# A graph-attention lookup: five columns on TensorE in every other batch, a transposed lookup table, and first-layer matmuls spread over the columns

**Trace summary.** One profiled execution on the slowest core, in us unless ns is written; L12 is line 12 of the kernel. 1 busy time (PEld: TensorE's weight loads), 2 busy tenths in 40 slices (PEclk: granted clock), 3 DMA queues, 4 the chain that ended last, 5 costly groups with the idle time before them and its releaser, 6 DMA issues.

```text
span 3030.0 us, 49660 instructions
## 1 busy us (share of the span) xinstructions
PE 2119.9 (70%) x17296; PEld 1821.6 (60%) x17296; DVE 2368.1 (78%) x5790; ACT 871.5 (29%) x1547; POOL 1973.3 (65%) x1973
## 2 busy tenths in 40 slices
PE   0567674168887888878887888878887888878000
PEld 0456563157776777767776777767776777767000
DVE  9899999967777777777777777776777777776577
ACT  0455553022222222232222222222222322222132
POOL 5533330177777777777777777777777777773574
PEclk9967765579999999999998899989999899988555
DMA  3211111111122222221222222221122211221333
GB/s 86 57 26 28 27 27 33 43 42 45 45 48 52 50 45 48 50 52 45 44 47 51 51 44 47 50 53 45 44 47 51 51 44 47 48 53 29 103 113 89
DMA packets 172196, 151.38 MB, mean 50 GB/s; under 512 B 88720, under 2 KB 151104, under 8 KB 170720
## 3 DMA queue, kind: packets, MB, share of 16 engines
q1 hardware_dynamic: 93216, 109.06, 11.8%
q0 software_dynamic: 61536, 37.39, 8.2%
q10 hardware_dynamic: 17392, 4.35, 0.6%
HBM read 94.85 MB, written 55.80 MB: 50 GB/s over the span
## 4 chain that ended last, share of the span: by engine, by line
DVE 54%; PE 20%; issue 11%; ACT 7%; POOL 5%; DVEq 1%; DMA 1%; SPq 1%; ACTq 0%; POOLq 0%
PE ps_sort L807 13%; DVE key_b L1234 8%; DVE key_b L1071 5%; DVE key_a L1071 5%; DVE shared L1309 5%; PE ps_att L820 4%; POOL spare L712 4%; DVE work L1215 4%; DVE shared L1228 3%; DVE add L1296 3%; ACT L976 3%; DVE run L1301 2%; DVE decay L1293 2%; ACT ex L965 1%; DVE ad L1277 1%
## 5 line engine op out<-in xcount | busy, mean ns | idle before, releaser
L691 POOL DMA_INDIRECT key_b<-node_table,src_i x1664 | 1635.7, 983 | 528.1 <-issue 494.5
L807 PE MATMUL ps_sort<-piece,work 128*128 128x256 bf16 x12288 | 1454.3, 278 | 16.8 <-DVE work L1215 16.8
L807 PEld LDWEIGHTS ps_sort<-piece,work 128*128 128x128 bf16 x12288 | 1228.8, 101 | 204.2 <-issue 34.6
L1228 DVE TENSOR_TENSOR shared<-ps_sort,low_mask 128x512 f32<-128x512 f32 x256 | 164.9, 686 | 456.1 <-PE ps_sort L807 453.9
L820 PE MATMUL ps_att<-big,w_s 128*128 (+1 forms) x512 | 198.6, 527 | 358.1 <-ACT hid L976 358.1
L965 ACT ACTIVATE ex<-expo 128x136 f32<-128x136 f32 x128 | 40.5, 316 | 1243.7 <-DVE expo L1289 1243.7
L820 PEld LDWEIGHTS ps_att<-big,w_s 128*128 128x128 f32 x512 | 118.8, 257 | 391.6 <-ACT hid L976 376.1
L1309 DVE TENSOR_TENSOR shared<-iota,shared 128x1024 bf16<-128x1024 bf16 x512 | 321.2, 685 | 0.0
L669 POOL DMA_INDIRECT shared<-vocabulary_rows,ids x128 | 152.9, 1194 | 236.9 <-DVE X L1132 185.5
L1234 DVE TENSOR_REDUCE key_b<-shared 128x64 f32<-128x1024 f32 x128 | 240.5, 1879 | 4.4
L1215 DVE TENSOR_SCALAR work<-near_code 128x512 bf16<-128x512 bf16 x1024 | 228.8, 294 | 0.0
(11 more groups left out here) (255 smaller groups left out, 2245.6 us busy)
## 6 DMA issues: line engine op xcount, KB each, us to landing
spare<-row_codes SPq DMA_DIRECT2D x128, 256.0 KB, 3.5
key_b<-node_table,src_i POOLq DMA_INDIRECT x1664
slot_rows<-orow SPq DMA_DIRECT2D x128, 204.0 KB, 1.9
expert_rows<-y_out SPq DMA_DIRECT2D x64, 256.0 KB
big<-expert_rows SPq DMA_DIRECT2D x8, 2048.0 KB, 7.8
vocabulary_rows<-big SPq DMA_DIRECT2D x4, 1088.0 KB
result<-shared ACTq DMA_DIRECT2D x8, 512.0 KB, 5.6
shared<-vocabulary_rows,ids POOLq DMA_INDIRECT x128, 2.6
```

What stands on the lines that cost most here:

```text
L691: pool.indirect_dma_start(grow[:, i % GROW, c, :], None, table, bass.IndirectOffsetOnAxis(ap=gidx[:, i * CH + c:i * CH + c + 1], axis=0)). ...
L807: m = pe.matmul(ps_own[s][:, c, :], onehot[:, s, l, c * P:(c + 1) * P], piece[:, k, l * L2:(l + 1) * L2, :].rearrange("p l f -> p (l f)"), ...
L1228: m = V.tensor_tensor(chosen[:, c:c + 2, :, :], ps_own[s][:, c:c + 2, :].rearrange("p c (l f) -> p c l f", l=L2), low_mask[:, c:c + 2, :]. ...
```

**Starting point.**

| | before |
|---|---|
| median of the timed runs | 3033.33 us |
| the profiled execution | 3031.74 us, span 3030.0 us |
| granted TensorE clock, mean | 0.846 |
| TensorE matmul busy | 2119.9 us (70%) |
| VectorE busy | 2368.1 us (78%) |
| GpSimd busy | 1973.3 us (65%) |
| ScalarE busy | 871.5 us (29%) |
| 1300 to 2500 us: TensorE, VectorE, GpSimd busy | 998.17, 904.19, 904.42 us of 1200 |
| 1300 to 2500 us: granted clock | 0.91 |

**Computes.**

```python
h = take(W.T, x)                    # 16,384 tokens, 64 features, vocabulary 4360
h = h + attn(layernorm(h))          # sigmoid attention inside each of 64 sequences of 256
# graph attention over 262,144 edges and 16,384 self loops: 4 heads x 4 experts
z = layernorm(h);  g = z @ W_gat                      # a node's 16 values
e = leaky_relu(a_src[src] + a_dst[dst])               # one value for each head and edge
ee = exp(e - segment_max(e, dst));  alpha = ee / segment_sum(ee, dst)
agg = segment_sum(g[src] * alpha, dst) + b_gat
scores = layernorm(agg).mean(over heads)              # top 2 of 4 experts, softmax
h = h + sum_e gate[e] * (gelu(z @ W1[e] + b1[e]) @ W2[e] + b2[e])
```

**Change tried.** OWNS = (5, 4): with `s` = 0 TensorE looks up five columns and GpSimd gathers twelve rows, with `s` = 1 four and thirteen. The fifth column's PSUM lies in the second half of the bank that also holds one of the two hidden buffers. The pieces of the table are stored as (high part, feature, low part) in place of (high part, low part, feature), so that the product in PSUM and `chosen` have the low part innermost and the reduction reads contiguous elements. The hidden matmuls stand behind columns 0 and 2 in place of 0 and 1. The code row, the one-hots and the masks follow the number of columns, some tiles share memory, and the pieces are converted head by head.

```diff
-    OWN, L1, L2 = 4, 8, 16
+    OWN, OWNS, L1, L2 = 5, (5, 4), 8, 16
...
-        chosen = shared[:, 6144:7168].rearrange("p (c l f) -> p c l f", c=OWN, l=L2)
+        chosen = shared[:, 6144:6144 + OWN * L2 * HE].rearrange("p (c f l) -> p c f l", c=OWN, l=L2)
...
-        piece = sb("piece", [P, PIECES, P, HE], BF16)
+        piece = sb("piece", [P, PIECES, L1, HE, L2], BF16)
...
+        ps_fifth = ps_att[0][:, 2 * P:4 * P]
         ps_hid = [ps_att[m][:, 0:2 * P] for m in range(2)]
...
+        def of_head(v, k, h):
+
+            if k is not None:
+                return v[:, k, :, h * EX:(h + 1) * EX, :].rearrange("p l e n -> p l n e")
+            return v[:, :, h, :].rearrange("p (l n) e -> p l n e", l=L1)
...
-                for c in range(OWN, CH):
+                for c in range(OWNS[i % 2], CH):
                     pool.indirect_dma_start(grow[:, i % GROW, c, :], None, table,
...
-                        m = pe.matmul(ps_own[s][:, c, :], onehot[:, s, l, c * P:(c + 1) * P],
-                                      piece[:, k, l * L2:(l + 1) * L2, :].rearrange("p l f -> p (l f)"),
+                        m = pe.matmul(ps_own[s][:, c, :] if c < 4 else ps_fifth, onehot[s][:, l, c * P:(c + 1) * P],
+                                      piece[:, k, l, :, :].rearrange("p f l -> p (f l)"),
...
-                        for c in range(OWN):
+                        for c in range(OWNS[1 - s]):
                             if more:
                                 m = own_column(1 - s, c)
-                            if s == 0 and c < 2:
-                                hidden(j, h, 2 * c)
-                                hidden(j, h, 2 * c + 1)
+                            if s == 0 and c == 0:
+                                pe.wait_ge(own_read, n + 3)
+                            if s == 0 and c % 2 == 0:
+                                hidden(j, h, c)
+                                hidden(j, h, c + 1)
                             if s == 1 and c < 2:
                                 expert(j, h, c)
...
-            act.activation(of_node(0), tab_h, ACT.Copy).then_inc(piece_ready, 1)
-            for k in range(1, PIECES):
-                act.wait_ge(rest_ready, k)
-                act.activation(of_node(k), rest, ACT.Copy).then_inc(piece_ready, 1)
+            for k in range(PIECES):
+                if k >= 1:
+                    act.wait_ge(rest_ready, k)
+                for h in range(HD):
+                    m = act.activation(of_head(piece, k, h), of_head(rest if k else tab_h, None, h), ACT.Copy)
+                m.then_inc(piece_ready, 1)
...
-                    m = V.tensor_scalar(onehot[:, s, l, :], near_code[:, s, :], float(l), None, ALU.is_equal)
+                    m = V.tensor_scalar(onehot[s][:, l, :], near_code[:, s, 0:OWNS[s] * P], float(l), None, ALU.is_equal)
...
-                for c in range(0, OWN, 2):
-                    m = V.tensor_tensor(chosen[:, c:c + 2, :, :],
-                                        ps_own[s][:, c:c + 2, :].rearrange("p c (l f) -> p c l f", l=L2),
-                                        low_mask[:, c:c + 2, :].unsqueeze(3).broadcast_to([P, 2, L2, HE]), ALU.mult)
+                for c in range(0, C, 2):
+                    w = min(2, C - c)
+                    found = ps_own[s][:, c:c + 2, :] if c < 4 else ps_fifth.unsqueeze(1)
+                    m = V.tensor_tensor(chosen[:, c:c + w, :, :], found.rearrange("p c (f l) -> p c f l", l=L2),
+                                        low_mask[:, c:c + w, :].unsqueeze(2).broadcast_to([P, w, HE, L2]), ALU.mult)
                 m.then_inc(own_read, 1)
...
-                chain.step(V.tensor_reduce(h_of, chosen.rearrange("p c l (h e) -> p c h e l", h=HD), AX.X, ALU.add))
+                chain.step(V.tensor_reduce(h_of, chosen[:, 0:C, :, :].rearrange("p c (h e) l -> p c h e l", h=HD), AX.X,
+                                           ALU.add))
```

More of the change, by code:

```diff
@@ L149, in build @@
         key_b = sb("key_b", [P, LANE])
-        work = sb("work", [P, 4096])
+        work = sb("work", [P, 4608])
         upper = work[:, 0:HALF]
@@ L159, in build @@
         top_half = work[:, 3712:3712 + P // 2]
-        onehot = work[:, :].bitcast(BF16).rearrange("p (s l e) -> p s l e", s=2, l=L1)
+        onehot = [work[:, a:b].bitcast(BF16).rearrange("p (l e) -> p l e", l=L1)
+                  for a, b in ((0, L1 * OWNS[0] * P // 2), (L1 * OWNS[0] * P // 2, L1 * (OWNS[0] + OWNS[1]) * P // 2))]
         shared = sb("shared", [P, 8192])
@@ L177, in build @@
         rest = shared[:, 4096:6144].rearrange("p (n h e) -> p n h e", h=HD, e=EX)
-        chosen = shared[:, 6144:7168].rearrange("p (c l f) -> p c l f", c=OWN, l=L2)
-        weighed = shared[:, 7168:7168 + OWN * 2 * HE].rearrange("p (c n f) -> p c n f", c=OWN, n=2)
-        code_f = shared[:, 2560:2560 + OWN * P].rearrange("p (c i) -> p c i", c=OWN)
-        code_i = shared[:, 3072:3072 + OWN * P].bitcast(I32).rearrange("p (c i) -> p c i", c=OWN)
+        chosen = shared[:, 6144:6144 + OWN * L2 * HE].rearrange("p (c f l) -> p c f l", c=OWN, l=L2)
+        weighed = shared[:, 7424:7424 + OWN * 2 * HE].rearrange("p (c n f) -> p c n f", c=OWN, n=2)
+        code_f = shared[:, 2176:2176 + OWN * P].rearrange("p (c i) -> p c i", c=OWN)
+        code_i = shared[:, 2816:2816 + OWN * P].bitcast(I32).rearrange("p (c i) -> p c i", c=OWN)
         gated = shared[:, 0:16 * EX * D].rearrange("p (k e d) -> p k e d", k=16, e=EX)
@@ L193, in build @@
         tabt = sb("tabt", [P, 2, 4, TAB_W])
-        hist = sb("hist", [P, P])
-        incl = sb("incl", [P, P])
+        hist = work[:, 0:P]
+        incl = work[:, P:2 * P]
         rowsum = sb("rowsum", [P, 1])
         rowoff = sb("rowoff", [P, 1])
-        end = sb("end", [P, P])
+        end = work[:, 2 * P:3 * P]
         endT = sb("endT", [P, NB + 32], U32)
@@ L231, in build @@
         lane_sum = sb("lane_sum", [P, 3, SUM_W])
-        laneT = sb("laneT", [SUM_W, 3, P])
-        lneg = sb("lneg", [SUM_W, P])
+        laneT = work[0:SUM_W, 3 * P:6 * P].rearrange("p (n l) -> p n l", n=3)
+        lneg = work[0:SUM_W, 6 * P:7 * P]
         lmax = sb("lmax", [SUM_W, P + 1])
-        lexp = sb("lexp", [SUM_W, 2, P])
+        lexp = work[0:SUM_W, 7 * P:9 * P].rearrange("p (n l) -> p n l", n=2)
         lsum = sb("lsum", [SUM_W, P + 1])
@@ L251, in build @@
         code_row = spare[:, 0:2 * OWN * P].rearrange("p (s e) -> p s e", s=2)
-        code_own = spare[:, 1024:1024 + OWN * P]
+        code_own = shared[:, 3456:3456 + OWN * P]
         trow = spare[:, 0:2 * TB * ROW_W].rearrange("p (s k f) -> p s k f", s=2, k=TB)
@@ L269, in build @@
         ps_value = ps_att[0]
-        ps_own = [ps_sort[:, m * 1024:(m + 1) * 1024].rearrange("p (c f) -> p c f", c=OWN) for m in range(2)]
+        ps_own = [ps_sort[:, m * 1024:(m + 1) * 1024].rearrange("p (c f) -> p c f", c=4) for m in range(2)]
+        ps_fifth = ps_att[0][:, 2 * P:4 * P]
         ps_hid = [ps_att[m][:, 0:2 * P] for m in range(2)]
@@ L549, in code_load @@
             def code_load(n, s):
-                sp.dma_start(code_row[:, s, :], codes[bass.ds(n, 1), :].broadcast_to([P, OWN * P])).then_inc(code_in[s], 16)
+                sp.dma_start(code_row[:, s, 0:OWNS[s] * P], codes[bass.ds(n, 1), 0:OWNS[s] * P].broadcast_to([P, OWNS[s] * P])
+                             ).then_inc(code_in[s], 16)
             for n in range(2):
@@ L795, in _ @@
             for c in range(OWN):
-                m = pe.transpose(ps_norm[:, c * P:(c + 1) * P], code_f[:, c, :], ident_f[:, :])
+                m = pe.transpose(ps_norm[:, c * P:(c + 1) * P] if c < 4 else ps_att[0][:, 0:P], code_f[:, c, :],
+                                 ident_f[:, :])
             m.then_inc(code_mm, 1)
@@ L813, in _ @@
             pe.wait_ge(onehot_ready, 1)
-            for c in range(OWN):
+            for c in range(OWNS[0]):
                 m = own_column(0, c)
@@ L932, in _ @@
             act.wait_ge(table_back, 16)
-            of_node = lambda k: piece[:, k, :, :].rearrange("p n (h e) -> p n h e", h=HD)
-            act.activation(of_node(0), tab_h, ACT.Copy).then_inc(piece_ready, 1)
-            for k in range(1, PIECES):
-                act.wait_ge(rest_ready, k)
-                act.activation(of_node(k), rest, ACT.Copy).then_inc(piece_ready, 1)
+            for k in range(PIECES):
[4 more added lines that the diff above has]
+                m.then_inc(piece_ready, 1)
             act.wait_ge(ffn_in, 16 * 3)
@@ L945, in _ @@
             act.wait_ge(code_mm, 1)
-            act.activation(code_own, ps_norm[:, :], ACT.Copy).then_inc(code_kept, 1)
+            act.activation(code_own[:, 0:4 * P], ps_norm[:, :], ACT.Copy)
+            act.activation(code_own[:, 4 * P:OWN * P], ps_att[0][:, 0:P], ACT.Copy).then_inc(code_kept, 1)
             def near(s, landed):
                 act.wait_ge(code_in[s], landed)
-                act.activation(near_code[:, s, :], code_row[:, s, :], ACT.Identity, bias=high_off[:, 0:1]
```

(32 more changed lines are left out.)

**After the run.** New time over old: 0.9923, so faster.

| | before | after |
|---|---|---|
| median of the timed runs | 3033.6 us | 3010.72 us (3008.18 to 3011.7) |
| ratio to before, 95% interval | 1 | 0.9923 (0.9906 to 0.994) |
| profiled span | 3030.0 us | 3009.6 us |
| first lookup's multiply to the last one | 631.0 to 2802.5, 2171.5 us | 647.6 to 2782.1, 2134.5 us |
| granted clock, 1300 to 2500 us | 0.91 | 0.96 |

The change makes the kernel 22.9 us faster, 0.8%. The main loop is 37.0 us shorter, and it begins 16.6 us later; the two nearly make up the difference of the spans, 20.4 us.

A forecast was written before the change was run, and what follows sets the result against it. The prediction took one closed chain, 34.14 us a pair through TensorE, VectorE and ScalarE, as the bound; 0.44 us less a pair, times 64 about 28 us, less 2 us for preparation, gave 3033 - 26 = 3007 us (2970 to 3027).

The forecast's parts named there:

- A closed chain sets a pair: Pair of batches: one closed chain sets its 34.14 us; moving the last two hidden matmuls takes one column, 3.04 us, off.
- The fifth column falls where VectorE sets the pace by a hair: First half of a pair: TensorE then sets it, at about 15.8 us, 2.5 us more than before.
- The saved gather counts little: GpSimd: 32.0 us for 25 gathers in place of 33.3 us for 26, near the limit but not the limit.
- The second half takes 17.9 us: Pair's half with TensorE's wait for the Gelu: about 17.9 us in place of 20.93 us.
- The contiguous reduction takes about 1.4 us for five columns: Lookup's reduction on VectorE: about 1.4 us for five columns, 1.88 us for four before; extra multiply and wider operations offset it.
- The preparation costs some 2 us: Before the main loop: an allowance of some 2 us for the longer preparation.
- A pair saves 0.44 us, 28 us in all: Main loop: a pair takes 33.7 us, 0.44 us less, times 64 about 28 us.
- The way to slower: TensorE, busier, loses clock; first-half columns stretch from 2.70 to 3.04 us, ending near 3115 us; chance of slower 0.09.

**Why the prediction was right, and where its terms were off.**

The forecast was 3007 us (2970 to 3027) and the kernel took 3010.72 us. "Before" is the kernel with four columns, the old table order and the hidden matmuls behind columns 0 and 1. The main cause of the gain is the place of the last two hidden matmuls: with them moved behind the third column, and nothing else, the kernel before took 2945.42 in place of 3033 us, although no gather was saved. The rest of the change gives most of that back. With the new table order, its preparation and the smaller edits added it took 2972.87 us, and with the fifth column as well 3010.72 us.

- *A closed chain sets a pair, through TensorE's columns, VectorE's lookup and scans and ScalarE's Gelu, and it loses one column.* Right. With the hidden matmuls put back behind columns 0 and 1, the changed kernel took 3262.43 us in one run, and a pair 37.5 in place of 33.56 us.
- *The fifth column falls where VectorE sets the pace by a hair, so TensorE takes over, at 15.8 us for that half.* Right; it measured 15.70 us. The fifth column alone costs time: with four columns in every batch and all else as changed the kernel took 2972.87 us.
- *The saved gather counts little.* Right. With the thirteenth gather kept beside the fifth column the kernel took 3008.71 us. But I held GpSimd to be near the limit, and not the limit before or after, and did not ask what it would do once the chain had lost its column with only four columns looked up: there GpSimd sets the loop, at 33.0 to 33.3 us a pair, and that is faster than the 33.56 us of TensorE's five-column chain.
- *The second half takes 17.9 us.* This is the half with TensorE's wait for the Gelu. The average came out close, but by luck. I carried over 2.08 us for the hidden matmuls and 3.04 us for the column, 5.12 us, as if these were their lengths. They are lengths with a stretch of low clock in them. At full clock the two steps take 3.75 us and that half 16.52 us; with the low stretch on them 5.43 us. Five pairs of six had it, which makes 5.15 us on average. With the wait filled by matmuls of zeros, none of the pairs looked at had it, and the kernel took 2919.04 us.
- *The contiguous reduction takes about 1.4 us for five columns, and the extra work gives the gain back.* Right. It takes 1.49 us, and from the lookup's multiply to the hidden matmuls VectorE and ScalarE need 12.64 us, where they needed 12.66 us. With the old order of the table the changed kernel took 3092.24 us, since the strided reduction of five columns takes 2.32 us on the chain. "Vector Engine (DVE) Microarchitecture Reference", section "Measured stream behaviour on trn2", in the Trainium skill, has 1.0417 ns per column plus about 75 ns; by that 1280 elements would be an estimated 1.41 us, and this trace has 1.49 us.
- *The preparation costs some 2 us.* This was the mis-sized term. The first multiply of the loop comes 16.6 us later. About 10 us is the new table order, as with the old order the loop began 10.1 us earlier: four conversions of 512 elements by ScalarE that write bf16 values 32 bytes apart take 8.77 us, one contiguous conversion of 2048 elements takes 1.91 us, and there are two such steps. Another 2.6 us is the first fifth column. Some 2.5 us lies in the sort before, which the change does not touch: the kernel with only the hidden matmuls moved was later by 2.4 us there, and the changed kernel with the thirteenth gather kept by only 0.2 us, so this much varies between executions. The last 1.4 us were not told apart.
- *A pair saves 0.44 us, 28 us in all.* It saves 0.58 us, and the loop 37.0 us. This gain, 9 us more than forecast, and the preparation, some 15 us more, partly cancel, so it was luck that the total came out nearer than its terms.
- *The way to slower was that a busier TensorE loses some clock.* The reverse happened: TensorE's busy time in 1200 us rose from 998 to 1092 us and the granted clock from 0.91 to 0.96, as its wait for the Gelu fell from 5.6 to 3.1 us. "TensorE: Matmul & The Clock Gate", section "What's actually happening", in the Trainium skill, says that the default state is throttled and that activity releases it; the trace agrees, and with the filled wait the clock was 1.00.

**What to carry to other kernels.**

When a change bundles several edits, price each against the limit that is left once the others have acted: here moving two hidden matmuls was worth 88 us. Once that was done GpSimd set the loop, so the fifth column bought nothing and cost 38 us, and the table order with its preparation came with another 27 us. If an engine's wait for another ends in a stretch of low clock, count the stretch to the wait, as here it went when the wait was filled: read the granted clock right behind the wait, and try harmless matmuls in it. A layout that makes a loop's read contiguous has to be paid for where it is written, here by 10 us of preparation; it pays where the read is on the chain that sets the loop, as in the changed kernel, which was 81.5 us slower with the old order.

**What the runs showed of the hardware that was not expected.**

- The low clock comes for a part of the pairs alone, with the same wait: behind 3.12 us of idleness at 2004.23 us the clock stayed at 1.00, behind 3.03 us at 2036.36 us it was 0.57. In the kernel before, with waits of 5.5 to 5.6 us, all seven pairs looked at between 1701 and 1907 us had it (2.07 or 2.08 us for the hidden matmuls in place of 1.13). With the wait filled down to 0.8 to 0.9 us, none of the pairs looked at did.
- 40 matmuls of zeros a pair, 2.40 us of work for nothing, made the changed kernel 91.7 us faster. GpSimd then needs (764.1 + 237.3) / 778 = 1.287 us a gather, 32.2 us for 25, just the pair's time, so that it stands as a second limit there (1500 to 2500 us):

```profile
L700 POOL DMA_INDIRECT key_b<-node_table,src_i x778 | 764.1, 982 | 237.3 <-issue 237.3
```

- ScalarE's conversion with bf16 writes 32 bytes apart takes about 4.6 times as long as the contiguous one for the same 2048 elements (8.77 against 1.91 us). It is also four operations in place of one and reads its source four values at a time, and no run tells these three apart.
